# The first query and key products in another order, with the flag sum between them

## What was changed

In each half, only the high-by-high products of q and k stay in the block that waits for the half's high part. The low-weight products become one product of 512 columns each for q and k, behind the flag sum. The high-by-low products go half by half instead of bank by bank. The product of the value and output weights (`ps_o`) moves behind the first gate and up products. On ScalarE the first float copy of the feed-forward weights moves behind the second rounding. POOL's `qk_lo` waits for all four normalized blocks instead of two.

```diff
@@ gpsimd
             pool.wait_ge(qk_hi_ready, 1)
-            pool.wait_ge(xn_ready[0], NB // 2)
+            pool.wait_ge(xn_ready[0], NB)
             nc.gpsimd.tensor_tensor(qk_lo[:].rearrange("p m e -> p (m e)"), qk_f[:, 0:2 * P],
@@ scalar
             high_ffn(0)
-            float_ffn(0)
             copy_first_xT(0)
             high_ffn(1)
             copy_first_xT(1)
+            float_ffn(0)
             float_ffn(1)
@@ tensor
                     nc.tensor.matmul(bank[:, cols], qk_hi[:, m], xT_hi[0][:, cols], start=(i == 0), stop=False)
+
+            def first_query_keys_by_low_weights():
                 pe.wait_ge(qk_lo_ready, 1)
                 for m, bank in enumerate((ps_q, ps_k)):
-                    nc.tensor.matmul(bank[:, cols], qk_lo[:, m], xT_hi[0][:, cols], start=False, stop=False)
-
-            def first_query_keys_by_low():
+                    nc.tensor.matmul(bank[:], qk_lo[:, m], xT_hi[0][:], start=False, stop=False)
+
+            def first_query_keys_by_low(i):
+                cols = HALVES[i]
+                pe.wait_ge(xT_lo_ready, i + 1)
                 for m, (bank, ready) in enumerate(((ps_q, q_psum_ready), (ps_k, k_psum_ready))):
-                    for i, cols in enumerate(HALVES):
-                        pe.wait_ge(xT_lo_ready, i + 1)
-                        mm = nc.tensor.matmul(bank[:, cols], qk_hi[:, m], xT_lo[0][:, cols], start=False, stop=(i == 1))
-                    mm.then_inc(ready, 1)
+                    mm = nc.tensor.matmul(bank[:, cols], qk_hi[:, m], xT_lo[0][:, cols], start=False, stop=(i == 1))
+                    if i == 1:
+                        mm.then_inc(ready, 1)
@@ tensor, the order at the start
             first_query_keys_by_high(0)
             transpose_first(1)
-            pe.wait_ge(vo_loaded, 16)
-            nc.tensor.matmul(ps_o[:, 0:P], vo_f[:, 0], vo_f[:, 1], start=True, stop=True).then_inc(vo_psum_ready, 1)
             first_query_keys_by_high(1)
             pe.wait_ge(consts_ready, 1)
             pe.wait_ge(n_beyond_ready, 1)
             nc.tensor.matmul(ps_z[0:1, 0:3], ones[:], n_beyond[:], start=True, stop=True).then_inc(beyond_total_ready, 1)
-            first_query_keys_by_low()
+            first_query_keys_by_low_weights()
+            first_query_keys_by_low(0)
+            first_query_keys_by_low(1)
             first_gate_up_by_low()
+            pe.wait_ge(vo_loaded, 16)
+            nc.tensor.matmul(ps_o[:, 0:P], vo_f[:, 0], vo_f[:, 1], start=True, stop=True).then_inc(vo_psum_ready, 1)
             pe.wait_ge(has_lo_ready, 1)
```

## The computation

```python
xn = (x - mean) / sqrt(var + 1e-5)
v = xn @ Wv * (1 - 0.99)
k = sigmoid(xn @ Wk + bk); q = sigmoid(xn @ Wq + bq)      # blocks of 128 tokens
a = einsum('bntd,bnsd->bnts', q, k) * decays               # within a block
y = einsum('bnts,bnsv->bntv', a, v) + (q @ decayed sum of k^T v of earlier blocks)
gate = xn @ (w_gate / 127).T; up = xn @ (w_up / 127).T
out = x + y @ Wo + (silu(gate) * up) @ (w_down / 127).T
```

## Where the time went without the edit

| | before |
|---|---|
| median of three runs | 95.93 us |
| the profiled execution's own time | 95.68 us |
| its span in the profile | 93.9 us |
| TensorE (PE) busy | 88.7 us, 95% |
| VectorE (DVE) busy | 70.2 us, 75% |
| POOL busy | 65.8 us, 70% |
| ScalarE (ACT) busy | 58.2 us, 62% |
| granted TensorE clock | 1.0 |
| chain that ended last | PE 84%, DVE 6%, ACT 3%, DMA 2% |

### Profiler output for the unedited kernel

How to read it: one execution, slowest core, us unless ns; L and a number is a source line. 1 busy time by engine, 2 the same in 40 slices (tenths; PEclk the granted TensorE clock), 3 DMA queues, 4 the chain that set the end, 5 groups by cost and what they waited for, 6 DMA issues and landing times.

```text
span 93.9 us, 1579 instructions
## 1 busy us (share of the span) xinstructions
PE 88.7 (95%) x532; PEld 76.6 (82%) x532; DVE 70.2 (75%) x176; ACT 58.2 (62%) x107; POOL 65.8 (70%) x94
## 2 busy tenths in 40 slices
PE   3988999999999999999999999999999999999980
PEld 3965788888988799888988899878988898888960
DVE  0696899949895889678994989588976895398830
ACT  2383798674768385947767376838684676737420
POOL 3275699999669965997599965996599758705500
PEclk9999999999999999999999999999999999999999
DMA  2975450000810045002700082004200150002003
GB/s 67 321 256 159 79 209 0 7 0 3 267 68 0 0 147 191 7 0 78 261 0 0 0 257 85 0 0 124 100 0 0 58 166 10 0 0 112 0 7 112
DMA packets 4617, 7.39 MB, mean 79 GB/s; under 512 B 512, under 2 KB 1792, under 8 KB 4608
## 3 DMA queue, kind: packets, MB, share of 16 engines
q1 hardware_dynamic: 3888, 6.69, 21.7%
q10 hardware_dynamic: 720, 0.59, 1.9%
HBM read 5.18 MB, written 2.10 MB: 78 GB/s over the span
## 4 chain that ended last, share of the span: by engine, by line
PE 84%; DVE 6%; ACT 3%; DMA 2%; issue 1%; DVEq 0%
PE ps_z L636 8%; PE ps_a L624 7%; PE ps_a L633 6%; PE ps_o L569 6%; PE ps_o L572 6%; PE ps_z L651 6%; PE ps_g L572 3%; PE ps_u L572 3%; PE ps_u L569 3%; PE ps_g L569 3%; PE ps_t L523 3%; DMA xt<-in_x_tok 2%; PE ps_t L620 2%; PE ps_k L572 2%; PE ps_k L569 2%; PE ps_k L561 2%
## 5 line engine op out<-in xcount | busy, mean ns | idle before, releaser
L246 POOL TENSOR_TENSOR h_lo<-h,h_hi 128x512 fp32r<-128x512 f32 x23 | 29.6, 1287 | 15.4 <-ACT h_hi L313 15.3
L313 ACT CAST h_hi<-h 128x512 fp32r<-128x512 f32 x24 | 14.8, 617 | 5.8 <-DVE h L429 5.8
L241 POOL TENSOR_SCALAR xn<-xt,minus_mean,rstd 128x128 f32<-128x128 f32 x28 | 12.1, 447 | 1.5 <-issue 1.3
L423 DVE SCALAR_TENSOR_TENSOR silu_g<-ps_g,sig_g 128x512 f32<-128x512 f32 x16 | 11.0, 686 | 2.1 <-ACT sig_g L309 2.1
L309 ACT ACTIVATE sig_g<-ps_g 128x512 f32<-128x512 f32 x16 | 9.6, 598 | 4.4 <-PE ps_g L572 4.4
L447 DVE TENSOR_TENSOR z_lo<-ps_z,z_hi 128x512 fp32r<-128x512 f32 x7 | 4.8, 693 | 8.8 <-ACT z_hi L327 8.8
L309 ACT ACTIVATE sig_g<-ps_q 128x512 f32<-128x512 f32 x8 | 4.8, 598 | 10.5 <-PE ps_q L572 10.5
L429 DVE SCALAR_TENSOR_TENSOR h<-ps_u,silu_g 128x512 f32<-128x512 f32 x16 | 11.0, 687 | 0.3
L569 PE MATMUL ps_o<-h_lo,ffn_hi 128*128 128x512 f32 (+1 forms) x24 | 10.7, 447 | 0.0
L572 PE MATMUL ps_o<-h_hi,ffn_hi 128*128 128x512 f32 (+1 forms) x24 | 9.3, 388 | 0.0
L251 POOL TENSOR_TENSOR qT<-q_sig,decay_c 128x512 f32<-128x512 f32 x7 | 9.0, 1292 | 0.0
(11 more groups left out here) (125 smaller groups left out, 217.8 us busy)
## 6 DMA issues: line engine op xcount, KB each, us to landing
xf<-in_x_feat SPq DMA_DIRECT2D x8, 256.0 KB, 2.9
xt<-in_x_tok SPq DMA_DIRECT2D x7, 256.0 KB, 2.8
out_y<-y_out SPq DMA_DIRECT2D x7, 256.0 KB, 2.1
ffn_int<-in_ffn_w SPq DMA_DIRECT2D x3, 192.0 KB, 3.7
out_y<-y_out SPq DMA_DIRECT2D x1, 192.0 KB, 1.9
qk_f<-in_qk_w ACTq DMA_DIRECT2D x1, 129.0 KB, 3.5
decay_c<-in_decay ACTq DMA_DIRECT2D x1, 128.5 KB, 3.8
xt<-in_x_tok SPq DMA_DIRECT2D x1, 128.0 KB, 2.3
```

Of the source, the lines that this page charges most:

```text
L241: nc.gpsimd.tensor_scalar(xn[p][:, n], xt[b][:, n], minus_mean[p][:, n:n + 1], rstd[p][:, n:n + 1], ALU.add, ALU.mult).then_inc(xn_ready[b ...
L246: nc.gpsimd.tensor_tensor(h_lo[:, c], h[:, c], h_hi[:, c].bitcast(F32), ALU.subtract).then_inc(h_lo_ready[c], 1)
L313: nc.scalar.copy(h_hi[:, c], h[:, c]).then_inc(h_hi_ready, 1)
L423: nc.vector.scalar_tensor_tensor(silu_g[:, c], gate_bank[c][:], SCALE, sig_g[:, c], ALU.mult, ALU.mult).then_inc(silu_ready, 1)
```

## On the chip

Change in run time: -0.45%.

The kernel became faster: the ratio to the kernel before is 0.9955, with a 95% interval of 0.9935 to 0.9975, which puts the 95.93 us at 95.50 us (95.93 x 0.9955). Some executions, of the kernel before too, took 1 to 3 us longer, and the profiled ones of this kind show TensorE's 512-column products in the opening 0.42 to 0.43 us apart instead of 0.23; the ratios leave out most of them, and of such a profile only the rows ahead of that stretch are used. The rows of after come from an execution of the change that took 95.24 us.

What follows compares the result with a forecast made beforehand. It took a chain hopping between ScalarE, TensorE and VectorE up to the first gate's sigmoid as the bound. Of 0.48 us gained at the flag's maximum, about 0.35 stays: 95.93 - 0.35 = 95.58 us, range 95.32 to 95.92.

Steps and rivals of the forecast that it cites:

- The second rounding 0.25 us earlier: First stage: with two low-weight products of 0.12 us gone from the first half, the second transposes and rounding come 0.25 us earlier.
- VectorE's second norm: Ahead of the second transposes: no longer beside POOL's difference, it should be done in time for their 0.25 us earlier start.
- The flag's maximum at about 8.4 us: Behind the flag sum: two low-weight products, another 0.23 us, go behind that sum, so the maximum moves from 8.91.
- the closing q product: End of the second half's q: moves 0.48 us earlier from 9.45, full-width low products filling TensorE at no more columns.
- the price of the value-output product: Ahead of the branch and first gate product: costs the queue about 0.22 us, so that gate product gains only about 0.3.
- The sum: At the long stretch of TensorE work: about 0.35 us of the gain arrives and is kept, giving 95.58 us.
- The way to slower: POOL's feed-forward differences wait for ScalarE's copies, end late, and the second sequence's norm holds up TensorE: 96.15 us.

## Review

### Why the forecast of a gain held, and which term of it was off

**The main cause.** The gain (0.43 us by the ratio of 0.9955, interval 0.9935 to 0.9975, and 0.45 us in the rows) is TensorE's order of work, in two nearly equal parts. The low-weight products of the first half no longer stand ahead of the second transposes: from the first rounding to the second it takes 1.19 us instead of 1.43. Those of the second half no longer stand ahead of the flag sum, which VectorE waits for before it takes the second low part: from the second rounding to the first gate's sigmoid it takes 3.26 us instead of 3.47. With the flag sum put behind the full-width low-weight products again and all else of the change kept, the profiled execution took 95.90 us (the ratio, 1.0049 with an interval of 0.9995 to 1.0102, takes in one more, of 96.86), and from the first rounding to that sigmoid it took 4.88 us, as before the change (4.90), where the change has 4.45. With the flag sum alone moved in the kernel before, that stretch took 4.68 us, the second part without the first. The first part was not run alone; it is the difference between these 4.68 us and the 4.45 of the change. ScalarE's moved float copy is not its cause: in the kernel before, ScalarE sat idle for 0.26 and 0.64 us ahead of the two roundings, waiting for TensorE.

| stage, us | before | change | change, flag sum late | flag sum moved alone |
|---|---|---|---|---|
| first to second rounding | 1.43 | 1.19 | 1.18 | 1.42 |
| second rounding to flag sum | 1.09 | 0.86 | 1.32 | 0.86 |
| second rounding to gate's sigmoid | 3.47 | 3.26 | 3.70 | 3.26 |
| first rounding to gate's sigmoid | 4.90 | 4.45 | 4.88 | 4.68 |

**The second rounding 0.25 us earlier: right.** It went from 7.59 to 7.36 us, by two products of 0.12 us. The prediction wanted VectorE's second norm in time for it, and it was: the pair of blocks took 0.59 us instead of 0.84 and was done by 6.55, 0.39 us before TensorE was free for the transposes at 6.94. POOL's move is not the cause: with POOL's difference put back beside the norm, the pair took 0.83 us again, and the second rounding came 1.21 us after the first, 0.02 us more than in the change. The Trainium skill says in "SBUF — State Buffer", section "Who interferes with whom", that VectorE in a two-port mode, which tensor_scalar can enter, and a GpSimd operation exclude each other for a whole instruction, while tensor_reduce on trn2 never contends. The trace agrees on both: the norm's pair took 0.83 to 0.84 us beside POOL's difference and 0.59 without, and the two reductions took 1.01 us beside it and 1.00 without.

**The flag's maximum at about 8.4 us: right; the closing q product behind it: not.** The maximum came at 8.45, from 8.91. The closing q product was expected to gain 0.48 us too and gained 0.30 (9.45 to 9.15): the second low part was there in time, but TensorE still had the full-width low products and the first half's low part ahead of it, which the prediction let fill TensorE at no cost. Little of this loss reached what follows: the q sigmoid gained 0.41 us (9.87 to 9.46), since the product showed 0.39 us until its end behind a wait and shows 0.28 where it follows others in the pipeline, and the low gate product gained 0.52 (9.91 to 9.39), as one k product stands between the two where there were two.

**The step that failed: the price of the value-output product.** The prediction gave it 0.22 us of TensorE's queue ahead of the first gate product, so that this product would gain only 0.3 us and hold the gate's sigmoid. The product cost 0.05 us between these two kernels: from the low up product to the gate product behind the branch it is 0.38 us with it and 0.33 without. In two more traces that distance was 0.44 us with it (the change with the flag sum late) and 0.35 without (the flag sum moved alone), so the cost is 0.03 to 0.11 us. Ahead of the branch TensorE's queue stood idle anyhow, and a part of the product ran in that idle time. The gate product gained 0.47 us (10.47 to 10.00) and the gate's sigmoid 0.44; it did not come to wait for the gate product, but starts 0.57 us behind the k sigmoid (10.05 to 10.62), as that one starts 0.59 behind the q sigmoid. With the product put back to its early place in the changed kernel the ratio was 0.9939 (0.9915 to 0.9962), against 0.9931 (0.9905 to 0.9956) for the change measured beside it; with the product alone moved late in the kernel before it was 0.9999 (0.9974 to 1.0025). These times allow up to 0.25% either way; the small cost rests on the rows. The sum was therefore 0.35 us where the trace has 0.45. The prediction also let 0.35 us reach the sigmoid where its own terms leave 0.26 for the gate product (0.48 - 0.22), with no row for the difference, so that its nearness to the measured time is in part luck.

**The way to slower did not open.** POOL's pair of feed-forward differences did start later, at 8.31 instead of 8.00 us, behind ScalarE's float copies, and took 1.98 us where it took 1.97. It ended at 10.29, and the second sequence's norm, for which VectorE's statistics now also come earlier, did not hold up TensorE: the first products for the decayed state came 0.45 us earlier (14.89 to 14.44), where the sigmoid had come 0.44 earlier.

### What to carry to other kernels

A tiny product that releases another engine belongs ahead of bulk products in TensorE's queue as soon as its input is there: here three columns behind two products of 0.23 us cost the whole chain 0.44 us. Price a product that is moved by the gap at its new place, too: ahead of a branch whose row shows idle time put down to "issue", a product whose two passes show 0.38 us cost 0.03 to 0.11. Where the stage moves by two or three tenths of a microsecond and the first load's landing by four, distances between rows of one stage tell what a ratio with an interval of half a per cent can't.

### What the runs showed that was not expected

Two things. The branch takes long enough that a part of a small f32 product fits into it. In the kernel before, the weight load of the gate product stands behind 0.36 us of idle time put down to issue, and the products on either side of the branch start 0.33 us apart, where 512-column products without a branch between them start 0.23 apart. With a product of two passes in that place the distance is 0.38 us in the change. And the chain that ended last moved from ScalarE and VectorE to TensorE in this stretch, although both kernels take the same time through it, 3.82 and 3.83 us from the gate's sigmoid to the state products:

```profile
10.24 0.25 PE ps_g L575
...
13.93 0.52 PE ps_t L523 x4
14.45 0.93 PE ps_a L636 x6
```

This is the chain of the kernel after from 4 to 20 us (start us, us, what). In the kernel before it went through the gate's sigmoid at 11.06 us, the silu and the mask of VectorE. The two paths arrive within 0.1 us of each other in both: VectorE's mask ends at 14.39 us in the change and TensorE's transposes of the second sequence at 14.45, and in the kernel before they end at 14.83 and 14.84. From the gate product, too, the state products start equally late, 4.44 and 4.42 us, so the rows do not tell which of the two paths carried the gain. An earlier sigmoid alone should so bring little from here on; that was not tried.
